# Cross attention regrouped as (E V) B + E t + x1, with the growing scan in VectorE's scratch bank

**Profile.** How to read it: one execution, slowest core, us unless ns; L and a number is a source line. 1 busy time by engine, 2 the same in 40 slices (tenths; PEclk the granted TensorE clock), 3 DMA queues, 4 the chain that set the end, 5 groups by cost and what they waited for, 6 DMA issues and landing times.

```text
span 120.0 us, 1864 instructions; the slowest of 8 cores (119.1 to 120.0 us)
## 1 busy us (share of the span) xinstructions
PE 108.1 (90%) x526; PEld 72.1 (60%) x526; DVE 106.2 (89%) x192; ACT 88.8 (74%) x229; POOL 80.8 (67%) x94
## 2 busy tenths in 40 slices
PE   6999999999996999789999989999989989599940
PEld 6944444754462844433558767788866777488720
DVE  1477999959999999999999998998999999999981
ACT  4103849999999699999999999969996753644500
POOL 7201697697969589979999599429885847232830
PEclk9999999999999999999999999999999999999999
DMA  3998999999995532000000140000000000000002
GB/s 67 226 245 265 262 334 305 337 326 300 320 333 195 175 79 98 0 0 0 0 0 5 25 150 3 0 0 0 5 0 3 0 0 0 0 5 0 0 0 87
DMA packets 5289, 12.45 MB, mean 104 GB/s; under 512 B 1184, under 2 KB 2464, under 8 KB 4896
## 3 DMA queue, kind: packets, MB, share of 16 engines
q1 hardware_dynamic: 4992, 12.21, 33.7%
q10 hardware_dynamic: 288, 0.14, 0.5%
HBM read 12.08 MB, written 0.26 MB: 103 GB/s over the span
## 4 chain that ended last, share of the span: by engine, by line
DVE 41%; PE 19%; ACT 17%; issue 11%; POOL 5%; DMA 4%; POOLq 1%; DVEq 0%; ACTq 0%
DVE bank L1148 11%; PE bank L892 7%; PE bank L874 5%; ACT x L596 5%; DMA wk<-w_kvr 4%; PE bank L876 4%; ACT x L584 4%; DVE ekv L1183 3%; DVE ekv L1166 3%; POOL rstd L376 3%; ACT x L605 2%; DVE bank L1177 2%; DVE xsb L1148 2%; DVE ekv L1214 2%; DVE xek L1257 2%
## 5 line engine op out<-in xcount | busy, mean ns | idle before, releaser
L874 PE MATMUL bank<-x,wk 128*128 128x512 f32 x48 | 25.1, 603 | 0.1
L876 PE MATMUL bank<-mixed,wk 128*128 128x512 f32 x48 | 24.5, 592 | 0.0
L979 PE MATMUL bank<-x_turned,gu 128*128 128x256 f32 x80 | 18.9, 382 | 1.2 <-DVE gated L1272 1.2
L979 PEld LDWEIGHTS bank<-x_turned,gu 128*128 128x128 f32 x80 | 14.9, 191 | 3.5 <-DVE gated L1272 1.7
L892 PE MATMUL bank<-wo,ekv 128*128 128x256 f32 x64 | 15.1, 386 | 1.4 <-ACT bank L643 1.2
L876 PEld LDWEIGHTS bank<-mixed,wk 128*128 128x128 f32 x48 | 9.1, 189 | 11.6 <-issue 10.6
L892 PEld LDWEIGHTS bank<-wo,ekv 128*128 128x128 f32 x64 | 11.7, 189 | 5.7 <-ACT bank L643 3.1
L874 PEld LDWEIGHTS bank<-x,wk 128*128 128x128 f32 x48 | 8.8, 194 | 9.0 <-issue 7.7
L420 POOL TENSOR_TENSOR hidden<-gated,half_up 128x256 f32<-128x256 f32 x10 | 6.8, 686 | 7.3 <-DVE gated L1272 4.2
L1148 DVE TENSOR_TENSOR_SCAN bank<-bank,ek 128x512 f32<-128x512 f32 x8 | 9.8, 1227 | 1.6 <-ACT ek L536 1.2
L353 POOL TENSOR_TENSOR mixed<-mixed,x 128x512 f32<-128x512 f32 x9 | 10.0, 1125 | 1.9 <-ACT mixed L556 1.9
(11 more groups left out here) (155 smaller groups left out, 257.2 us busy)
## 6 DMA issues: line engine op xcount, KB each, us to landing
x<-x_turned SPq DMA_DIRECT2D x11, 256.0 KB, 8.0
gu<-gate_up SPq DMA_DIRECT2D x1, 2560.0 KB, 15.5
rows<-x_rows SPq DMA_DIRECT2D x4, 512.0 KB, 7.5
ctx<-ctx_turned SPq DMA_DIRECT2D x4, 512.0 KB, 6.9
dn<-down SPq DMA_DIRECT2D x1, 1280.0 KB, 18.3
wk<-w_kvr SPq DMA_DIRECT2D x5, 128.0 KB, 5.9
wo<-w_o SPq DMA_DIRECT2D x1, 256.0 KB, 6.8
out<-total SPq DMA_DIRECT2D x2, 128.0 KB, 1.7
```

The lines of the kernel that those rows point to most:

```text
L874: pe.matmul(bank[:, :], wk[:, m, j, 1, :], x_in(b, 2), start=True, stop=False)
L876: pe.matmul(bank[:, :], wk[:, m, j, 0, :], mixed[:, b % PARITY, m, :], start=False, stop=True)\
L979: last = pe.matmul(kvr_banks[u % 2][:, g * OWN:(g + 1) * OWN], gu[:, k, u, g, :], x2_turned[:, k, :], start=g == 0 and k == 0, stop=k == J ...
```

**Starting point.**

| | before |
|---|---|
| time, median (lowest to highest) | 121.86 us (121.82 to 132.62), 3 runs |
| the profiled execution, time and span | 121.76 us, span 120.0 us |
| spans of the 8 cores | 119.1 to 120.0 us |
| granted TensorE clock | 0.990 to 0.999 |
| VectorE (DVE) busy | 106.2 us, 89%, 192 instructions |
| TensorE (PE) busy | 108.1 us, 90%, 526 |
| ScalarE (ACT) busy | 88.8 us, 74%, 229 |
| GpSimd (POOL) busy | 80.8 us, 67%, 94 |
| chain of waits, by engine | DVE 41%, PE 19%, ACT 17%, issue 11%, POOL 5%, DMA 4% |

**Computes.**

```python
def step(carry, xs):
    A, Bm = carry
    kk, vv, t = xs
    out = A + jnp.exp(u + kk) * (vv * Bm + jnp.maximum(t - 1.0, 0.0))
    inc = jnp.where(t == 0.0, 0.0, 1.0)
    A = ed * A + inc * jnp.exp(kk) * vv
    Bm = eg * Bm + inc * jnp.exp(-kk)
    return ((A, Bm), out)
...
x = _layernorm(x + _L0_xattn_ref(x, ctx_1024, L0_xattn_w, L0_xattn_u), axis=-1)
```

**Change tried.** The growing scan writes `scan_bank` in place of an SBUF tile. One product, always on VectorE, multiplies it with E V, which has to be there by then. E is multiplied with t' in place, x1 is added, and one sum joins the two. The decaying scan and its sum follow as before. The table of what VectorE does changes, the context's load no longer waits for the value product, and the orders of all four engines are written anew.

```diff
-        xek, xekv, xsb = [skewed(n, SKEW, PARITY, JT, T) for n in ("xek", "xekv", "xsb")]
+        xek, xekv = [skewed(n, SKEW, PARITY, JT, T) for n in ("xek", "xekv")]
...
         ON_VECTOR = {
-            "check": ((0, 1),),
-            "estimate": ((0, 1), (3, 0), (3, 1)),
-            "in": ((2, 0), (2, 1), (3, 1)),
-            "value": ((0, 1), (1, 1), (2, 0), (2, 1), (3, 0), (3, 1)),
-            "timed": ((0, 0), (2, 0), (2, 1), (3, 0), (3, 1)),
-            "boost": ((0, 1), (3, 1)),
+            "check": ((0, 1), (3, 1)),
+            "estimate": ((0, 1), (3, 1)),
+            "in": ((3, 0), (3, 1)),
+            "timed": (),
+            "boost": ((0, 1), (1, 1), (3, 0), (3, 1)),
         }
...
                     for j in range(JT):
                         sync.wait_ge(*product_at("in", b - PARITY, j))
-                        sync.wait_ge(*product_at("value", b - PARITY, j))
...
             def cross_timed(b, j):
-                pool.wait_ge(*product_at("value", b, j))
-                pool.tensor_tensor(xenk[:, p, j, :], xenk[:, p, j, :], tm[:, :], ALU.add).then_inc(pool_timed, 1)
+                pool.wait_ge(*product_at("in", b, j))
+                pool.tensor_tensor(xek[:, p, j, :], xek[:, p, j, :], tm[:, :], ALU.mult).then_inc(pool_timed, 1)
+            def cross_residual(b, j):
                 pool.wait_ge(*product_at("timed", b, j))
                 pool.wait_ge(x1_copied, at(b, j))
                 pool.tensor_tensor(xek[:, p, j, :], xek[:, p, j, :], x1_turned[:, p, j, :], ALU.add).then_inc(pool_s, 1)
+            def cross_boost(b, j):
+                pool.wait_ge(dve_vb, at(b, j))
+                pool.wait_ge(*sum_at(b, j))
+                pool.tensor_tensor(xek[:, p, j, 2:T], xenk[:, p, j, 2:T], xek[:, p, j, 2:T], ALU.add).then_inc(pool_joined, 1)
...
             def growing_scan(b, j):
                 dve.wait_ge(xenk_done, at(b, j))
                 p = b % PARITY
-                scan(xsb[:, p, j, 2:T], xeg, xenk[:, p, j, 1:T - 1], j).then_inc(xsb_done, 1)
+                scan_bank_free()
+                scan(scan_bank[:, 2:T], xeg, xenk[:, p, j, 1:T - 1], j).then_inc(xsb_done, 1)
...
-            def cross_value(b, j):
-                dve.wait_ge(in_ctx[b], 16)
+            def cross_grown(b, j):
+                dve.wait_ge(*product_at("in", b, j))
                 dve.wait_ge(xsb_done, at(b, j))
-                V.tensor_tensor(xenk[:, p, j, :], xsb[:, p, j, :], ctx[:, p, j, :], ALU.mult).then_inc(dve_vb, 1)
+                V.tensor_tensor(xenk[:, p, j, 2:T], xekv[:, p, j, 2:T], scan_bank[:, 2:T], ALU.mult).then_inc(dve_vb, 1)
+                scan_reader[:] = dve_vb, at(b, j)
...
             def cross_sum(b, j):
                 dve.wait_ge(xsa_done, at(b, j))
-                dve.wait_ge(*sum_at(b, j))
+                dve.wait_ge(*product_at("boost", b, j))
                 V.scalar_tensor_tensor(xek[:, p, j, 2:T], scan_bank[:, 2:T], xeu_inv[:, j:j + 1], xek[:, p, j, 2:T],
                                        ALU.mult, ALU.add).then_inc(r2_done, 1)
```

VectorE's own versions of `cross_timed` and `cross_boost` change in the same way. Its order for the end of the cross attention, before and after:

```diff
-            growing_scan(3, 0)
-            keep_sums(1)
-            cross_value(3, 0)
-            cross_timed(3, 0)
-            decaying_scan(3, 0)
-            keep_sums(2)
-            growing_scan(3, 1)
-            router_moments(0)
-            gate_hidden(6)
-            cross_value(3, 1)
-            cross_in(3, 1)
-            cross_timed(3, 1)
-            cross_sum(3, 0)
-            logits(0)
-            cross_boost(3, 1)
-            gate_hidden(7)
-            decaying_scan(3, 1)
-            scores(0)
-            cross_sum(3, 1)
-            compare(0)
-            gate_hidden(8)
+            cross_in(3, 0)
+            cross_in(3, 1)
+            growing_scan(3, 0)
+            keep_sums(1)
+            cross_grown(3, 0)
+            decaying_scan(3, 0)
+            cross_boost(3, 0)
+            gate_hidden(6)
+            cross_sum(3, 0)
+            keep_sums(2)
+            growing_scan(3, 1)
+            router_moments(0)
+            cross_grown(3, 1)
+            cross_boost(3, 1)
+            gate_hidden(7)
+            decaying_scan(3, 1)
+            logits(0)
+            cross_sum(3, 1)
+            scores(0)
+            compare(0)
```

More of the change, by code:

```diff
@@ L85, in build @@
         halves = sb("halves", [P, NT * B])
-        tm = skewed("tm", SKEW, T)
+        tm = sb("tm", [P, T])
         tm_i = xenk[:, 0, 0, :].bitcast(I32)
@@ L149, in build @@
         pool_s, r2_done, sq_done = sem("pool_s"), sem("r2_done"), sem("sq_done")
-        pool_xekv, pool_vb, pool_timed, pool_y = [sem(n) for n in ("pool_xekv", "pool_vb", "pool_timed", "pool_y")]
-        dve_xekv, dve_vb, dve_timed, dve_y = [sem(n) for n in ("dve_xekv", "dve_vb", "dve_timed", "dve_y")]
+        pool_xekv, pool_timed = sem("pool_xekv"), sem("pool_timed")
+        dve_xekv, dve_timed, dve_vb, pool_joined, dve_joined = [sem(n) for n in (
+            "dve_xekv", "dve_timed", "dve_vb", "pool_joined", "dve_joined")]
         routed, sums_copied, sums_turned, sums_kept = [sem(n) for n in (
@@ L249, in build @@
             "in": (pool_xekv, dve_xekv),
-            "value": (pool_vb, dve_vb),
             "timed": (pool_timed, dve_timed),
-            "boost": (pool_y, dve_y),
+            "boost": (pool_joined, dve_joined),
         }
@@ L447, in _ @@
             mix(2, 1)
+            check(1, 0)
+            scale_and_shift(0)
             part(3)
-            scale_and_shift(0)
-            check(1, 0)
             estimate(1, 0)
-            mix(3, 0)
+            newton(1, 0)
             check(1, 1)
+            cross_in(0, 0)
+            cross_in(0, 1)
             estimate(1, 1)
[L455 to L459, removed]
+            cross_timed(0, 0)
             cross_residual(0, 0)
             cross_timed(0, 1)
+            cross_boost(0, 0)
+            cross_residual(0, 1)
+            check(2, 0)
             scale_and_shift(1)
-            cross_residual(0, 1)
+            mix(3, 0)
             mix(3, 2)
+            cross_in(1, 0)
             mix(3, 1)
-            check(2, 0)
-            cross_in(1, 0)
-            cross_in(1, 1)
             estimate(2, 0)
             own_scale_and_shift()
-            cross_value(1, 0)
+            cross_in(1, 1)
+            cross_timed(1, 0)
             newton(2, 0)
@@ L474, in _ @@
             check(2, 1)
-            cross_timed(1, 0)
-            cross_boost(1, 0)
-            cross_residual(1, 0)
             check(3, 0)
             cross_timed(1, 1)
+            cross_residual(1, 0)
+            cross_boost(1, 0)
             scale_and_shift(2)
-            cross_boost(1, 1)
             cross_residual(1, 1)
+            estimate(3, 0)
+            newton(3, 0)
             hide(0)
             hide(1)
-            newton(3, 0)
-            check(3, 1)
+            cross_in(2, 0)
+            cross_timed(2, 0)
+            cross_in(2, 1)
+            cross_residual(2, 0)
             hide(2)
+            hide(3)
+            cross_timed(2, 1)
             cross_boost(2, 0)
-            hide(3)
-            cross_residual(2, 0)
             scale_and_shift(3)
+            cross_residual(2, 1)
             cross_boost(2, 1)
-            cross_residual(2, 1)
             hide(4)
+            cross_timed(3, 0)
+            cross_residual(3, 0)
+            cross_timed(3, 1)
+            cross_residual(3, 1)
             hide(5)
-            cross_in(3, 0)
-            cross_boost(3, 0)
-            cross_residual(3, 0)
+            hide(6)
             router_rstd(0)
-            cross_residual(3, 1)
-            hide(6)
             hide(7)
+            router_rstd(1)
             hide(8)
-            router_rstd(1)
             hide(9)
@@ L736, in _ @@
             negate_mean(0)
+            inverse(1, 0)
             square_rows(0)
-            inverse(1, 0)
             exp_k(1, 1)
-            scale_shifted(3, 0)
+            refine(1, 0)
             exp_r(1, 1)
@@ L743, in _ @@
             log(1, 1)
-            refine(1, 0)
             inverse(1, 1)
             exp_k(2, 0)
-            copy_x1(0, 0)
             exp_x1(0, 0)
             exp_minus_x1(0, 0)
+            exp_x1(0, 1)
+            copy_x1(0, 0)
             copy_x1(0, 1)
             exp_minus_x1(0, 1)
-            exp_x1(0, 1)
             seed(1)
             exp_r(2, 0)
+            scale_shifted(3, 0)
             scale_shifted(3, 2)
@@ L757, in _ @@
             log(2, 0)
-            inverse(2, 0)
             row_sums(1)
             negate_mean(1)
+            inverse(2, 0)
             square_rows(1)
@@ L763, in _ @@
             exp_r(2, 1)
+            refine(2, 0)
             square(0, 0)
@@ L767, in _ @@
             exp_k(3, 0)
+            exp_x1(1, 0)
+            copy_x1(1, 0)
             exp_minus_x1(1, 0)
-            copy_x1(1, 0)
-            exp_x1(1, 0)
+            exp_minus_x1(1, 1)
+            exp_r(3, 0)
+            own_moments()
             exp_x1(1, 1)
+            log(2, 1)
```

(169 more changed lines are left out.)

16 lines of the change are left out of this document (4 added, 12 removed).

**Outcome.** Run time went down by 0.56%.

| | before | after |
|---|---|---|
| time, median (lowest to highest), 6 runs each | 121.84 us (121.66 to 132.62) | 121.25 us (121.07 to 132.32) |
| ratio of after to before, 95% interval | | 0.9944 [0.9933, 0.9956] |
| profiled execution, time and span | 121.76 us, span 120.0 us | 121.22 us, span 119.4 us |
| VectorE busy | 106.2 us, 192 instructions | 106.3 us, 188 instructions |
| GpSimd busy | 80.8 us | 83.4 us |

The change makes the kernel faster by 0.56%, about 0.7 us. The forecast was 1.2%. VectorE has four instructions fewer (two products or sums, and two that cleared the edges of the growing scan's tile) and is just as long busy. The times near 132 us are of executions in which cores of a die were granted a clock near 0.82, and the ratio leaves them out.

A forecast was written before the change was run, and what follows sets the result against it. The prediction took VectorE to bound the kernel between about 10 and 112 us. From 121.86 us it took 1.1 us of VectorE work and 0.4 us of idle time, giving about 120.4 us, range 118.4 to 122.5.

The forecast's parts named there:

- VectorE bounds the kernel from 10 to 112 us: Between about 10 and 112 us VectorE is the limit, busy 14.79 and 13.91 of 15 us in two middle stretches.
- VectorE's list becomes 1.1 us shorter: VectorE's products and sums fall from 11.3 to 10.1 us; less the bank's cost, about 1.1 us, nearly all on the path.
- The bank costs 20 ns for each growing scan, 0.16 us in all: Growing scans moved to the scratch bank take 1,224 ns against 1,204, 0.16 us in all.
- GpSimd's extra work has no price: GpSimd gets about 2 x 1.09 us more work, unpriced as it has 4.48 us free in the second middle stretch.
- Some 0.4 us of idle time goes: Shorter dependences around the growing scan remove some 0.4 us of VectorE's idle time, 1.09 us in the second middle stretch.
- The strongest way to the other side: Eight grown products hold the bank awaiting GpSimd's E V products: 4.4 us new idle, 124.8 us; slower by over 2%: 0.11.

**Why the prediction was wrong in its size.**

The main cause of the measured outcome, a ratio of 0.9944 where 0.988 was forecast: the regrouped arithmetic shortened VectorE's instructions, but more of them have to wait for the VectorE instruction just ahead, and that gave the saving back. From the first point that both kernels reach together to the end, on core 0, VectorE's listed durations fell from 94.85 to 92.93 us, 1.92 us less. What early starts take off that sum, less the gaps behind an own instruction that had to be waited for, fell from 5.70 to 3.49 us, a loss of 2.21 us. VectorE's waits for other engines fell from 2.08 to 1.22 us. Together that is the 0.58 us gained in this stretch. With the same order and arithmetic but the growing scan in an SBUF tile of its own, so that it neither waits for the scratch bank nor holds it, 4.89 us are taken off: so some 1.4 us of the loss are the waits for the bank, and some 0.8 us the new order and arithmetic.

- **VectorE bounds the kernel from 10 to 112 us: right, at the full clock.** From 26.5 us to the end VectorE waits for other engines for only 2.08 us before and 1.22 us after; just ahead of that it waits 1.28 us for TensorE in both. At a mean granted clock of 0.83, TensorE was busy for 124 us, VectorE waited 6.0 us for one line of its matmuls, and the change was worth nothing (1.0009 [0.9996, 1.0022]).
- **VectorE's list becomes 1.1 us shorter: the step that failed.** It became some 0.3 us longer. The prediction priced each instruction at its listed duration, 0.68 to 0.74 us, and gave no price to what lies between two of them. Start to start, a product or sum that the next instruction doesn't wait for takes 0.60 us, and nearly all that were taken out are of that kind. A product that the next scan waits for takes 0.77 to 0.79 us, and five of the eight put in are; one that a sum waits for takes 0.70 us, and two are; one isn't waited for. So two instructions fewer (14 for 16) are worth 0.78 us by that count, where their durations fell by 1.8 us.
- **The bank costs 20 ns for each growing scan, 0.16 us in all: the term that was mis-sized.** The duration did rise by just that (1,204 to 1,224 ns). But a scan into a bank waits for the bank's last reader, and the scan behind waits for the new product: starts of this kind went from 6 to 12, and each comes 0.10 us after the listed end of the reader and not 0.08 us before. The eight growing scans take 0.52 us more from start to start, the other scans 0.49 us, and the quotients, numerators and last sums beside them 0.67 us; part of this is the order, as 17 instructions now stand right behind the scan whose result they read, and 10 did before. With the growing scan in a tile of its own and the bank's waits kept, the kernel took 133.42 us; with these waits dropped it took 132.48 us, so they cost 0.94 us even at a clock of 0.83, where VectorE waits far more for TensorE. At the full clock their price, 1.4 us of VectorE's list, is read from two traces, and no pair of runs isolated it.
- **The bank had a gain that the prediction didn't see.** With the growing scan in its own SBUF tile, in the new order, and no wait for the bank by it or its product, the kernel stood at 1.0196 [1.0158, 1.0233] of the kernel before at the full clock, 2.5% above the changed one. The product that reads two SBUF tiles took 1,073 ns beside GpSimd, and 676 ns when it read the bank; the forecast had 742 ns for it, from the kernel before, so against the forecast the bank's gain is 0.5 us. The Trainium skill, in "SBUF — State Buffer", section "Who interferes with whom", says that a VectorE instruction with two SBUF inputs contends with a GpSimd instruction that reads SBUF, and that one with at most one SBUF input, outside the modes with two ports, doesn't. The traces agree: none of the eight products that read the bank took over 0.69 us, and GpSimd was at work beside every one of them.
- **GpSimd's extra work has no price: right as far as it was tested.** It came out at 2.6 us (2.2 had been expected). Without its eight time products, 9 us of work, the changed kernel took 132.79 us, the same as with them, at the clock of 0.83. At the full clock VectorE's list of waits has GpSimd only at the very end, with 0.5 us; no run at that clock took its load away.
- **Some 0.4 us of idle time goes: right, 0.62 us of waits over 0.15 us each, and 0.86 us of all.** VectorE's four waits for turned sums of TensorE (0.45 and 0.18 us), for an inverse of ScalarE (0.37 us) and for a sum of GpSimd (0.22 us) are gone; two of 0.30 us for ScalarE came.
- **The strongest way to the other side, VectorE waiting at each grown product for GpSimd's E V product: didn't happen.** None of the eight products waited for GpSimd by the profile.

What the new order did by itself, apart from the regrouping, wasn't isolated. The 0.86 us that VectorE's other instructions lost from start to start, and the waits that fell, may be its work or that of the shorter dependences; no run told them apart.

**What to carry to other kernels.**

On an engine that is the limit, price an instruction by the distance from its start to the next start, and ask whether the next one waits for it: by these traces an independent one is worth 0.60 us of its listed 0.68, and one that the next scan waits for costs 0.78. Count this for the order too, as an instruction right behind the one whose result it reads loses its early start. A buffer that several producers share puts every pair of reader and next writer in line, so count those pairs before sharing it. And where GpSimd is busy, having one of two operands in PSUM can be worth more than such waits cost: here 2.5% of the time at the full clock with both effects together, and nothing at 0.83.

**What the runs showed of the hardware.**

- VectorE begins an instruction that has nothing to wait for mostly 0.08 to 0.09 us before the listed end of the one ahead, and one that waits for it 0.03 to 0.11 us after that end. The Trainium skill, in "VectorE: DVE Perf Modes", section "The DRAIN you can't avoid", says of copies in a chain that a semaphore after each costs nothing extra. In these traces of other instructions it is the wait for it that costs: the same 0.67 us product signals one each time, and the next start came after 0.59 us where it didn't wait, and after 0.78 us where it did.
- A product of two SBUF tiles on VectorE took 0.68 us alone and in most cases 0.92 to 1.59 us beside a GpSimd product, and the next product of GpSimd took 1.54 us and not 1.09.
- The same kernel took 121.8 us at a mean granted TensorE clock of 0.99 to 1.00, 128.9 us at about 0.90 and 132.7 us at 0.83, and a gain of 0.56% at the full clock was none at 0.83. A change that acts on VectorE has to be judged at the clock at which VectorE is the limit.
